# Row maxima of two score units in one instruction, with four and two banks instead of three and three

## The edit

The maximum of two units whose scores lie in neighbouring banks is taken by one instruction, over 2 x 512 columns with two results a row. The scores by query rotate through four banks and the scores by key through two. The waits follow: scores by query wait for the pair that used the bank, and scores by key for the exponential two units back.

```diff
-    s_bank, st_bank = (lambda p: m.psum[:, p % 3, :]), (lambda t: m.psum[:, 3 + t % 3, :])
+    s_bank, st_bank = (lambda p: m.psum[:, p % 4, :]), (lambda t: m.psum[:, 4 + t % 2, :])
...
-                if p >= 3:
-                    pe.wait_ge(s["max_done"], p - 2)
+                if p >= 4:
+                    pe.wait_ge(s["max_done"], p // 2 - 1)
...
-                if i >= 3:
-                    pe.wait_ge(s["exp_done"], i - 2)
+                if i >= 2:
+                    pe.wait_ge(s["exp_done"], i - 1)
...
-            def maximum(p):
+            def maxima(p):
+
                 n, u = divmod(p, UNITS)
-                dve.wait_ge(s["s_ready"], p + 1)
-                nc.vector.tensor_reduce(shift(n)[:, u // 4, u % 4, 0:1], s_bank(p), AX.X, ALU.max, negate=True)\
-                    .then_inc(s["max_done"], 1)
+                dve.wait_ge(s["s_ready"], p + 2)
+                nc.vector.tensor_reduce(shift(n)[:, u // 4, u % 4:u % 4 + 2, 0], m.psum[:, p % 4:p % 4 + 2, :], AX.X, ALU.max,
+                                        negate=True).then_inc(s["max_done"], 1)
...
-                dve.wait_ge(s["max_done"], UNITS * (n + 1))
+                dve.wait_ge(s["max_done"], UNITS // 2 * (n + 1))
...
-                if p < HW_SLOTS:
-                    maximum(p)
+                if p < HW_SLOTS and p % 2:
+                    maxima(p - 1)
```

## The program it belongs to

```python
# _L2_ffn_ref
q, k, v = split_heads(x @ Wq), split_heads(x @ Wk), split_heads(x @ Wv)
scores = jnp.einsum('bhqd,bhkd->bhqk', q, k) / jnp.sqrt(jnp.float32(HD))
attn_w = jax.nn.softmax(scores, axis=-1)
ctx = jnp.einsum('bhqk,bhkd->bhqd', attn_w, v)
ctx = ctx.transpose(0, 2, 1, 3).reshape(b, s, d)
attn_out = ctx @ Wo + bo
...
# _L3_attn_ref
scores = jnp.einsum('bhqd,bhkd->bhqk', q, k) * d ** (-0.5)
attn = jax.nn.softmax(scores, axis=-1) * (s / np.sqrt(s - 1.0))
out = jnp.einsum('bhqk,bhkd->bhqd', attn, v) * s ** (-0.5)
```

## Baseline

| what | us |
|---|---|
| median of three runs (lowest to highest) | 4241.05 (4233.63 to 4241.86) |
| the profiled execution's own time | 4255.51 |
| its span in the profile | 4253.4 |
| busy TensorE matmul, VectorE, ScalarE, GpSimd | 3599.8, 2737.4, 2262.4, 1920.6 |
| maxima of the two stages, 512 of them: busy | 326.7 |
| idle of VectorE just before them | 101.6 |
| exponentials of the two stages, 512 of them: busy | 284.8 |
| idle of ScalarE just before them | 158.9 |

### One profiled run, no edit

One profiled execution on the slowest core, in us unless ns is written; L12 is line 12 of the kernel. 1 busy time (PEld: TensorE's weight loads), 2 busy tenths in 40 slices (PEclk: granted clock), 3 DMA queues, 4 the chain that ended last, 5 costly groups with the idle time before them and its releaser, 6 DMA issues. The chain is left out here.

```text
span 4253.4 us, 69032 instructions
## 1 busy us (share of the span) xinstructions
PE 3599.8 (85%) x21732; PEld 2255.3 (53%) x21732; DVE 2737.4 (64%) x5593; ACT 2262.4 (53%) x5180; POOL 1920.6 (45%) x1891
## 2 busy tenths in 40 slices
PE   5799987999879998879998667668699688796986
PEld 3466664666656666646666434346577232573332
DVE  3577675777757776757767545467465587475783
ACT  1555544655545655455554434456344367684664
POOL 0688544888428884468854111125132011331111
PEclk7899998999989999989999888889899699897898
DMA  0211021111211111111102100011000000110000
GB/s 20 64 36 39 26 89 52 37 37 29 83 53 36 39 39 58 58 46 36 38 26 89 50 6 3 15 60 71 32 1 1 29 6 8 61 60 23 5 6 15
DMA packets 73059, 157.63 MB, mean 37 GB/s; under 512 B 27280, under 2 KB 28560, under 8 KB 64912
## 3 DMA queue, kind: packets, MB, share of 16 engines
q1 hardware_dynamic: 72720, 153.50, 11.5%
HBM read 92.75 MB, written 1.97 MB: 22 GB/s over the span
## 5 line engine op out<-in xcount | busy, mean ns | idle before, releaser
L481 POOL TENSOR_TENSOR by_head<-by_head,small 128x128 f32<-128x128 f32 (+3 forms) x1024 | 782.0, 793 | 148.6 <-DVE small L510 147.6
L438 ACT ACTIVATE by_head<-psum,small 128x128 f32<-128x128 f32 (+3 forms) x1024 | 534.8, 532 | 454.1 <-DVE small L506 454.1
L1296 PE MATMUL psum<-h_parts,w_parts 128*128 128x512 f32 x1920 | 500.6, 402 | 12.4 <-DVE h_parts L1555 12.2
L506 DVE TENSOR_REDUCE small<-psum 128x1 f32<-128x128 f32 (+3 forms) x1024 | 429.5, 481 | 80.1 <-PE psum L363 78.1
L1296 PEld LDWEIGHTS psum<-h_parts,w_parts 128*128 128x128 f32 x1920 | 373.0, 195 | 96.9 <-issue 13.5
L1296 PE MATMUL psum<-parts,w_parts 128*128 128x512 f32 x1152 | 346.7, 417 | 67.8 <-DVE parts L1490 62.8
L800 DVE TENSOR_REDUCE tmp<-psum 128x1 f32<-128x512 f32 x512 | 326.7, 682 | 101.6 <-PE psum L663 101.6
L373 PE MATMUL psum<-const,by_head 128*128 128x128 f32 x2560 | 374.5, 275 | 10.0 <-ACT gates L445 7.1
L373 PEld LDWEIGHTS psum<-const,by_head 128*128 128x128 f32 x2560 | 293.6, 141 | 158.5 <-issue 134.4
L746 ACT ACTIVATE by_head<-psum 128x512 f32<-128x512 f32 x512 | 284.8, 601 | 158.9 <-PE psum L673 156.9
L358 PE MATMUL psum<-big,p 64*128 64x128 f32 (+3 forms) x2048 | 350.7, 461 | 4.3 <-ACT by_head L438 2.2
(11 more groups left out here) (307 smaller groups left out, 6978.4 us busy)
## 6 DMA issues: line engine op xcount, KB each, us to landing
tmp<-tmp SPq DMA_DIRECT2D x768, 64.0 KB, 2.0
gates<-gates_by_expert SPq DMA_DIRECT2D x39, 1024.0 KB, 5.6
w<-l0f_experts_dram SPq DMA_DIRECT2D x36, 384.0 KB, 3.0
by_head<-gates_by_expert SPq DMA_DIRECT2D x10, 1024.0 KB, 5.4
w<-l0f_attn_dram SPq DMA_DIRECT2D x4, 1408.0 KB, 7.3
h<-x SPq DMA_DIRECT2D x20, 256.0 KB, 2.3
w<-l2f_experts_dram SPq DMA_DIRECT2D x9, 514.5 KB, 3.5
w<-l1f_experts_dram SPq DMA_DIRECT2D x9, 448.0 KB, 3.3
```

The lines of the kernel that those rows point to most:

```text
L438: nc.scalar.activation(probs(u), s_bank(u), ACT.Exp, bias=neg_max(u), accum_out=row_sum(u))\
L481: nc.gpsimd.tensor_tensor(probs(u), probs(u), row_inv(u).to_broadcast([P, width(u // 2)]), ALU.mult)\
L506: nc.vector.tensor_reduce(neg_max(u), s_bank(u), AX.X, ALU.max, negate=True).then_inc(s["max_done"], 1)
L1296: ins = nc.tensor.matmul(bank, w_part(a, slot, name, f), values(b), start=first and i == 0, stop=last and i == 2)
```

## Expected

The prediction took no single engine as the bound: VectorE and TensorE hold each other up in the two 16-head stages. 4,241 - 37 (pairs) + 20 (lost bank and coarser release) = 4,224 us, range 4,194 to 4,260 us.

## Timing with the edit

The kernel now needs 1.3% more time.

| | before | after |
|---|---|---|
| median of four runs, us (lowest to highest) | 4241.45 (4233.63 to 4250.98) | 4296.17 (4284.63 to 4305.63) |
| ratio, 95% interval | | 1.0127 [1.0102, 1.0151] |
| the profiled execution's own time, us | 4255.51 | 4295.69 |
| span of that profile, us | 4253.4 | 4293.3 |
| mean granted clock of that profile | 0.914 | 0.908 |

The change makes the kernel 54.7 us slower by medians. In the two profiles the two stages together take 55.7 us more, and the rest of the program, which is the same, happened to take 15.8 us less.

The account below looks back on a forecast made before the run.

Parts of the forecast that it names:

- A pair takes about 1,220 ns instead of 1,364: Maxima in the two 16-head stages: pairing removes VectorE's fixed cost, about 145 ns; 256 pairs save 37 us of VectorE.
- Most of that counts: Loop maxima, scores, maxima: most of the 37 us counts; in 220 us score weight loads idled 65.7 us behind maxima.
- coarser release: Score banks: a pair starts only after its second score and frees both banks at its end; within the 20 us.
- Two banks carry 542 ns a unit: Scores by key: exponential 601 ns, score 483 ns, so 542 a unit, under 680; lost bank and coarser release cost 20 us.
- bursts after a long TensorE block have less slack: Scores by key on two banks: bursts behind long TensorE work have less slack; no size of its own, within the 20 us.
- The other side: In-order TensorE stalls on exponentials, 0.12 us over 512 units, 61 us, less 37: 4,265 us; slower by over 0.2%, chance 0.25.

## Looking back

### Why the prediction was wrong

The prediction was 4,224 us, faster; the kernel became slower, 4296.17 us against 4241.45, ratio 1.0127 [1.0102, 1.0151]. The main cause is the third bank of the scores by key, which the change takes for the scores by query. With that bank taken away alone, and maxima one by one in three banks as before, the kernel took 4312.29 us, 1.0145 [1.0101, 1.0189], which is the whole loss. With pairs in place, giving the bank back was worth 44 us (4330.29 to 4286.24 us, in a variant that takes the maximum over half of the keys to free it).

Step by step:

- *A pair takes about 1,220 ns instead of 1,364, so 256 pairs save VectorE 37 us.* The duration is right, 1,221 ns. The saving is mis-sized: it was 16.7 us. The prediction multiplied a record's duration by the count, 512 x 682 ns = 349 us, but two single maxima in a row overlap by 0.08 us, and the 512 were busy for 326.7 us; the 256 pairs are busy for 310.0.
- *Most of that counts, because VectorE's maxima hold up TensorE.* Wrong, and the step by which a gain was forecast. The evidence was 65.7 us of a 220 us stretch in which the weight loads of the scores stood idle behind maxima. A weight load overlaps the matmuls ahead of it, and its idle time isn't TensorE's: over both stages of the kernel before the loads stood idle behind maxima for 163.3 us, and the matmuls of those same scores for 6.4 us. The Trainium skill ("PSUM — Partial Sum Buffer", section "Engine vs sequencer instructions") says that TensorE's queue lets a weight load overlap matmuls in flight while matmuls start in program order; the trace agrees on the overlap, with those two numbers. In a step at full clock of 14.78 us TensorE's matmuls were busy 13.57 us, and it waited 0.7 us until a step's maxima were split into two parts for TensorE to turn them, 0.5 us until they were added to the queries, and for no single maximum. With two banks for scores by key, pairs or single maxima made no difference that was measured: 4296.17 us (1.0127) with pairs and 4302.29 us (1.0115) with single maxima, and 15.33 and 15.35 us a step. So the pairs' saving and their coarser release, which the prediction also priced, together left nothing that shows in the time. No gain came from pairs where three banks were left, either, as far as the variant shows.
- *Two banks carry 542 ns a unit, so the lost bank costs, with the coarser release, 20 us.* Wrong in size by a factor of three: the bank alone cost 65 us by medians (4312.29 against 4247.15 us in the same series). The prediction did say that bursts after a long TensorE block have less slack, but no row stood behind its 20 us, and the 542 ns take exponentials and scores as an even flow. TensorE's queue holds them in bursts between its long blocks: behind the projection of the queries stand three scores by key, and then the product with the values. With three banks TensorE wrote all three and went on to the product, and ScalarE worked them off meanwhile. With two it stops at the third for 0.49 us, until the exponential of the first is done, and everything queued behind moves. The price of the bank, 0.56 to 0.60 us a step, stood in three comparisons: 14.77 to 15.36 us with single maxima, 14.77 to 15.33 for the whole change, 14.97 to 15.57 with pairs in the variant.
- *The other side: TensorE stalls on exponentials, 0.12 us a unit, 61 us, less 37 us.* The mechanism was right. That 61 us are near the 65 us by the lost bank alone is luck: 0.12 us was a supposition, and at full clock the bank cost 0.56 to 0.60 us a step of 16 units, 0.04 us a unit, at one or two places of a step; the rest came in stretches at a lower clock. The 37 us to be subtracted were not there.
- The clock was left out. A step's 0.56 us over 32 steps are 18 us of the 54.7. The rest is lost at the start of a stage, at its end and in stretches in the middle, where the granted clock mostly stands at 0.50, which is 1.2 GHz, and where the stages stay longer after the change. With the values projected for the first batch only, the stretches in the middle vanish from both kernels, and 4268.36 - 4220.72 = 47.6 us of difference remain. By those two profiles the stage times differ by 43.7 us: 13.4 in the first three steps of the stages, 12.5 in the 22 steps at full clock behind them, 19.5 in the ends behind those, and 1.7 less ahead of the first step (steps counted from where VectorE starts to split the maxima). How much of the start and the ends is the bank's wait itself and how much the lower clock that goes with it was not separated.

### What to carry to other kernels

Read an in-order engine's waits from the row of the work it does, not from the row of the loads that run ahead of it; only the first showed here what a faster neighbour would give. Price work by the busy time of its group, not by one record's duration times the count, where records overlap. Size the banks between two engines by the writer's burst, here three scores by key between two long blocks of its queue, and not by the mean rates of writer and reader. Before moving a bank from one queue to another, take it away alone: that run showed the whole loss.

### What the runs showed of the hardware

- A maximum over two neighbouring banks in one instruction took 1,221 ns for 2 x 512 columns, 143 ns less than two of 682 ns. It saved only 65 ns of busy time a pair (326.7 to 310.0 us over 256 pairs), since of two single maxima in a row the second starts 0.08 us before the record of the first ends (1.28 us for two). Reading 256 columns each of two units twice, from one bank, took the same (1,220 ns).
- Once the granted clock stood at 1.00, the added waits of up to 0.49 us in every step didn't bring it down: with the values projected only once it stayed there for at least eleven steps (168.7 us) on end in each stage of the changed kernel. The Trainium skill ("TensorE: Matmul & The Clock Gate", section "A second HAM failure mode: psum-queue depth-cycling") tells of a kernel in which short idles between groups of matmuls, as banks are cycled, keep the clock going up and down. The added waits here are short idles between matmuls on cycled banks too, and in these rows they alone did not do so.
- Each fall of the granted clock in the middle of a stage, in the kernel before and the changed one, came at or just behind an idle of 1.85 us of the matmuls ahead of the values' projection. The clock outlasted that idle at three of six projections before the change and at none of six after, in one profile each. In the first steps of a stage it also fell without that projection (at 3389 us in the kernel before).
